# A 20-row bf16 product made 128 rows tall with zeros, and its results kept three groups ahead in four banks

### What is the reference?

```python
def _L0_gnn_ref(x, edge_index, edge_weight, wq, bq, ...):     # N = 3125 nodes, D = 256, E = 100000 edges
    q, k, v = linear(x, wq, bq), linear(x, wk, bk), linear(x, wv, bv)
    src, dst = (edge_index[0], edge_index[1])
    scores = jnp.sum(q[dst] * k[src], axis=-1) * scale
    scores = scores + (edge_weight[:, None] @ we + be)[:, 0]
    seg_max = jax.ops.segment_max(scores, dst, num_segments=n)
    exp_s = jnp.exp(scores - seg_max[dst])
    denom = jax.ops.segment_sum(exp_s, dst, num_segments=n)
    attn = exp_s / jnp.maximum(denom[dst], 1e-12)
    out = jax.ops.segment_sum(v[src] * attn[:, None], dst, num_segments=n)
    x = layer_norm(x + out + linear(x, ws, bs), g1, b1)
    ffn = linear(jax.nn.gelu(linear(x, w_ff1, b_ff1)), w_ff2, b_ff2)
    return layer_norm(x + ffn, g2, b2)
...
    x = x + _L0_gnn_ref(_layernorm(x), edge_index, edge_weight, ...)
    x = x + _L0_ffn_ref(_layernorm(x)[None], ...)[0]          # a layer of 32 experts, one for each node
```

### What does the change do?

The product of the distances reads all 128 partitions: rows 20 to 127 of both of its operands are zeros. The first memset of the rows is new, and the loads of the rows wait for it. The distances are issued three groups ahead, and each group of four in turn has its own bank (2, 3, 6, 7); before, they were two ahead in banks 2 and 3. The computed values are the same.

```diff
-        dist_rhs = sb("dist_rhs", [GC * DIST, GC * LO], BF16)
+        dist_rhs = sb("dist_rhs", [P, GC * LO], BF16)
...
-        dist_rows = view(LOADG * CHUNK)[0:GC * DIST, :].bitcast(BF16).rearrange("p (s c) -> p s c", s=2)
+        dist_rows = view(LOADG * CHUNK).bitcast(BF16).rearrange("p (s c) -> p s c", s=2)
...
+        DIST_AHEAD = 3
+
+        def dist_bank(j):
+
+            return bank[(2, 3, 6, 7)[j % STAGES]]
...
             sp.wait_ge(terms_stored, 16 * SUB * SBLK)
+            sp.wait_ge(ones_set, 2)
             load_rows(0, 0)
...
+            nc.gpsimd.memset(dist_rows[:, :, :], 0.0).then_inc(ones_set, 1)
+            pool.wait_ge(ones_set, 1)
             nc.gpsimd.memset(dist_rows[0:2 * GC, :, :], 1.0).then_inc(ones_set, 1)
...
             def columns(g, j, i):
-                s, q = j % 2, j % STAGES
+                q = j % STAGES
...
-                    ins = nc.scalar.activation(Ys[:, q, k, :], bank[2 + s][:, k * LO:(k + 1) * LO], ACT.Relu,
+                    ins = nc.scalar.activation(Ys[:, q, k, :], dist_bank(j)[:, k * LO:(k + 1) * LO], ACT.Relu,
                                                scale=nval_tab[:, bass.ds(i, 1)])
...
-            pe.wait_ge(ones_set, 1)
+            pe.wait_ge(ones_set, 2)
...
-            def distances(g, s, j, loads):
+            def distances(j, loads):
...
-                mm(bank[2 + s][:, 0:GC * LO], dist_rows[:, j // LOADG, c:c + CHUNK], dist_rhs[:, :], start=True,
+                mm(dist_bank(j)[:, 0:GC * LO], dist_rows[:, j // LOADG, c:c + CHUNK], dist_rhs[:, :], start=True,
                    stop=True).then_inc(dist_done, 1)
 
-            distances(0, 0, 0, 1)
-            distances(1, 1, 1, 1)
+            for j in range(DIST_AHEAD):
+                distances(j, 1)
...
-                    if k == SUB and not (isinstance(i, int) and i == TURNS - 1 and j >= BODY - 2):
-                        distances(g + 2, s, (j + 2) % BODY, i + 1 + (j + 2) // BODY)
+                    if k == SUB and not (isinstance(i, int) and i == TURNS - 1 and j >= BODY - DIST_AHEAD):
+                        distances((j + DIST_AHEAD) % BODY, i + 1 + (j + DIST_AHEAD) // BODY)
```

### Where does the old version spend its time?

How to read it: one execution, slowest core, us unless ns; L and a number is a source line. 1 busy time by engine, 2 the same in 40 slices (tenths; PEclk the granted TensorE clock), 3 DMA queues, 4 the chain that set the end, 5 groups by cost and what they waited for, 6 DMA issues and landing times.

```text
span 1754.7 us, 41101 instructions
## 1 busy us (share of the span) xinstructions
PE 1625.4 (93%) x9862; PEld 1295.7 (74%) x9862; DVE 1073.4 (61%) x2995; ACT 944.5 (54%) x2928; POOL 722.0 (41%) x1148
## 2 busy tenths in 40 slices
PE   6979999999999999999789999999999998993786
PEld 5967777777777777777578888888888877982454
DVE  6825777777777777777655555555555546986222
ACT  4747888888888888888533333333333333540111
POOL 0036666666666666666211111101111103761554
PEclk9989999999999999999899999999999998995988
DMA  8252333333333333333631221122221130123663
GB/s 186 65 143 74 96 94 95 95 94 95 95 95 94 95 95 94 95 94 94 155 90 72 73 72 73 77 79 79 79 77 72 67 89 7 62 67 91 196 179 103
DMA packets 215820, 164.28 MB, mean 94 GB/s; under 512 B 41024, under 2 KB 207885, under 8 KB 212548
## 3 DMA queue, kind: packets, MB, share of 16 engines
q1 hardware_dynamic: 184826, 96.77, 20.9%
q0 software_dynamic: 16544, 57.40, 9.2%
q10 hardware_dynamic: 14400, 9.55, 1.9%
HBM read 82.33 MB, written 85.50 MB: 96 GB/s over the span
## 4 chain that ended last, share of the span: by engine, by line
PE 86%; DMA 4%; DVE 3%; issue 2%; another core or an unknown queue 2%; ACT 2%; POOL 1%; ACTq 0%; POOLq 0%; DVEq 0%
PE bank L1480 31%; PE bank L1513 16%; PE bank L1501 12%; PE bank L1464 9%; PE bank L1520 3%; PE bank L1545 3%; PE bank L1401 3%; PE bank L1553 2%; DMA arena<-rows_dram,arena 2%; PE bank L1406 1%; PE bank L1408 1%; DMA arena<-adj,gidx 1%; PE bank L1384 1%; PE bank L1602 1%
## 5 line engine op out<-in xcount | busy, mean ns | idle before, releaser
L820 ACT ACTIVATE arena<-bank,tables 128x128 f32<-128x128 f32 x2048 | 585.4, 369 | 125.4 <-PE bank L1464 125.0
L1480 PE MATMUL bank<-arena 128*125 128x128 f32 x4096 | 584.0, 286 | 1.1 <-ACT arena L820 1.1
L1480 PEld LDWEIGHTS bank<-arena 128*125 128x125 f32 x4096 | 486.4, 187 | 117.3 <-issue 115.8
L654 POOL TENSOR_SCALAR arena<-iota_row,held 128x125 f32<-128x125 f32 x768 | 464.4, 617 | 236.3 <-PE bank L1480 214.3
L1143 DVE SCALAR_TENSOR_TENSOR arena<-arena,tables,bank 125x128 f32<-125x128 f32 x1023 | 350.9, 343 | 191.8 <-PE bank L1480 185.8
L1513 PE MATMUL bank<-V,arena 125*125 125x256 f32 x1250 | 296.9, 382 | 5.6 <-ACT arena L846 5.6
L846 ACT COPY arena<-bank 125x500 f32<-125x500 f32 (+1 forms) x175 | 90.8, 533 | 379.0 <-PE bank L1520 379.0
L1117 DVE TENSOR_TENSOR arena<-iota_row,tables 128x250 f32<-128x250 f32 x640 | 266.5, 417 | 9.0 <-issue 8.8
L1513 PEld LDWEIGHTS bank<-V,arena 125*125 125x125 f32 x1250 | 223.7, 189 | 38.1 <-ACT arena L846 10.3
L674 POOL COPY gidx<-arow 125x1 uint32 (+1 forms) x25 | 37.5, 1499 | 458.1 <-DVE wk_sb L1184 458.1
L1184 DVE CUSTOM_DVE_ANT_0 arena<-arena 125x3200 f32<-125x3200 f32 x25 | 87.3, 3493 | 222.6 <-ACT arena L829 222.6
(11 more groups left out here) (239 smaller groups left out, 1598.8 us busy)
## 6 DMA issues: line engine op xcount, KB each, us to landing
adj<-arena SPq DMA_DIRECT2D x512, 125.0 KB
q_dram<-arena ACTq DMA_DIRECT2D x25, 125.0 KB
wq_sb<-q_dram SPq DMA_DIRECT2D x25, 125.0 KB, 7.8
rows_dram<-tables SPq DMA_DIRECT2D x25, 125.0 KB
rows_dram<-x SPq DMA_DIRECT2D x25, 125.0 KB
arena<-term_rows SPq DMA_DIRECT2D x192, 8.0 KB
V<-in_x SPq DMA_DIRECT2D x5, 560.0 KB
tables<-in_x SPq DMA_DIRECT2D x5, 560.0 KB
```

The lines of the kernel that those rows point to most:

```text
L654: ins = nc.gpsimd.tensor_scalar(Xs[:, j % STAGES, k, :], iota_row[:, 0:TILE], held[:, h, c:c + 1], None, ALU.is_equal)
L820: ins = nc.scalar.activation(Ys[:, q, k, :], bank[2 + s][:, k * LO:(k + 1) * LO], ACT.Relu, scale=nval_tab[:, bass.ds(i, 1)])
L1480: ins = mm(o, Xs[:, j % STAGES, k, :], Ys[:, j % STAGES, k, :], start=(k % SUB == 0), stop=(k % SUB == SUB - 1))
```

### How fast was the old version?

| | before |
|---|---|
| time, median of 3 | 1762.24 us (1760.01 to 1762.26) |
| profiled execution | 1756.44 us, span 1754.7 us |
| PE, PEld busy | 1625.4 us (93%), 1295.7 us (74%) |
| DVE, ACT, POOL busy | 1073.4 us (61%), 944.5 us (54%), 722.0 us (41%) |
| L1480, the products | 4096 passes, 584.0 us busy, mean 286 ns |
| L1464, the distances | 512 matmuls, 197.0 us busy, mean 385 ns |
| L820, the columns | 2048 activations, 585.4 us busy, 125.4 us idle before them |

### What was predicted before the run?

TensorE bounds the loop at 1.39 us a group; without the break 1.14, with stores and row loads 1.23: (1.39 - 1.23) x 512 = 82 us off 1762, about 1680 us. No range given; 31 us gain if stores bind, 1765 us at worst.

### Faster or slower?

Faster: a run takes 2.9% less time than it did.

| | before | after |
|---|---|---|
| time, median of 4 | 1761.12 us (1759.87 to 1762.26) | 1710.26 us (1707.7 to 1712.19) |
| ratio | | 0.971 (0.9694 to 0.9727) |
| span of the profiled execution | 1754.7 us | 1709.2 us |
| stores issued, first to last | 142.9 to 862.2 us | 143.4 to 811.0 us |
| one group, from the stores between 160 and 700 us | 1.39 us | (699.2 - 160.0) / 418 = 1.29 us |

The kernel is 51 us faster. The whole gain is in the adjacency loop, since the attention behind it begins 50.0 us earlier. Over 512 groups, 0.096 us a group is 49 us.

What follows compares the result with a forecast made beforehand.

Steps and rivals of the forecast that it cites:

- about 0.25 us in each of the 512 groups: Adjacency loop: switching between 20-row and 128-row products twice a group loses 0.25 us, up to 128 us in all.
- the prediction had 1.14: TensorE, adjacency loop: eight passes at 0.92 us plus distances at about 0.22 make 1.14 us a group instead of 1.39.
- The strongest doubt in the prediction: Adjacency loop: f32/bf16 type change makes the gap; loop stays at 1.39 us, memsets add, 1765 us; no chance given.
- the part of keeping ScalarE fed: Adjacency loop: ScalarE needs 1.13 us a group for its activations; the third group ahead in four banks keeps it fed.
- 1.23 us a group and so 82 us: Adjacency loop: a group falls from 1.39 to 1.23 us, over 512 groups 82 us off 1762.
- the 31 us that it gave for stores that bind hard: Adjacency stores: if they bind hard at 1.33 us a group, a gain of 31 us remains; no chance given.
- 125 KB at 109 GB/s, 1.17 us: Adjacency stores: 125 KB a group moved at 109 GB/s makes a group cost 1.17 us.
- The 95 GB/s that it gave these stores: Adjacency stores before the change: 125 KB a group move at 95 GB/s, with densest stretches reaching 116.
- Its step from 1.17 to 1.23: Adjacency loop: row loads share the stores' queue, so it took 1.23 us a group rather than 1.17.

### Why was the prediction right, and where it missed?

**The main cause: the 20-row product broke TensorE's stream.** The kernel took 1710.26 us in place of 1761.12. In the loop that builds the adjacency table, one bf16 product that multiplied over 20 rows (the distances) stood among f32 products of 128 rows. The prediction said that this cost about 0.25 us in each of the 512 groups, and that the same product with zero rows up to 128 would not. That held, at 0.30 us. With the 128 rows alone, the look-ahead left as before, the kernel took 1704.58 us, 0.9678 (0.9655 to 0.97) of the time before. With the look-ahead alone it took 1760.49 us, 0.9999 (0.9986 to 1.0012). A distance product went from 0.32 to 0.22 us of the chain of waits and eight passes of the product behind it from 1.07 to 0.87, so TensorE's work fell from 1.39 to 1.09 us a group; the prediction had 1.14, as it took the eight passes for 0.92. The weight load behind the distances had waited 0.23 us, and afterwards did not. The granted clock was 1.00 in this stretch before and after.

**It is not the type, and the cost comes in one step.** The strongest doubt in the prediction was that the change between f32 and bf16 made the gap. The types are the same in all kernels here, and the gap went, so it was not that. With 64 rows the kernel took 1760.66 us, with the very pieces of before (0.32 and 1.07 us); with 96 rows, in a single execution, the pieces were 0.22 and 0.88 us, as with 128. So the break lies between 64 and 96 rows. The Trainium skill, page TensorEngine Tiling (Array Packing), section Tiling Modes, lists 32-row and 64-row tiles beside the whole array and says that a change of mode drains TensorE; that 20 and 64 rows cost the same and 96 nothing agrees with it. No record of these runs names the mode of a product, so this last link is argued and not shown.

**The look-ahead did nothing.** The prediction gave the third group of distances ahead the part of keeping ScalarE fed. The kernel without it was as fast as the one with it, or a trifle faster (0.9678 against 0.971, in intervals that just overlap).

**The step that missed is what a group would cost once TensorE no longer set the pace.** The prediction took 1.23 us a group and so 82 us; it was 1.29 us, and 51 us came off. That lies between its forecast and the 31 us that it gave for stores that bind hard. It had named the stores of the table to DRAM, but priced them by bytes (125 KB at 109 GB/s, 1.17 us) and not by the time for which they hold a buffer. (The 95 GB/s that it gave these stores counts the row loads in; 125 KB every 1.39 us is 92.) From issue to landing a store took 3.60 us at the median and up to 4.68; with the 1.13 us of sums and waits around it, four buffers make a loop that reached 5.36 us for four groups, or 1.34 a group, in its slower rounds. Before the change the stores landed a little sooner (3.35 us at the median, 4.21 at most), and the 5.56 us of TensorE's work for four groups covered them. VectorE's waits for stores went from 7 to 198 between 160 and 800 us. With eight buffers in place of four, and nothing else changed, they fell to 2 and the kernel took 1680.38 us, 0.9557 (0.9532 to 0.9583): 30 us of what had been forecast lay there. A group was then 1.23 us, the very number of the prediction, but only with a change that it did not have. Its step from 1.17 to 1.23 for the row loads in the same queue was not worked out, so that the number was met exactly is in part luck.

**What stays beyond that is the queue.** With eight buffers an issue of a store took 819 ns instead of 264 and TensorE waited 57 times for row loads behind the stores, at up to 111 GB/s and 0.3 of the DMA engines. When each store was issued as 112 and 13 partitions, the same bytes moved at up to 230 GB/s. So what holds the rate is how a transfer of 125 partitions is spread. The Trainium skill, page DMA: Bandwidth & Descriptors, section Why a DMA increments its semaphore by 16 and not by 1, says that a transfer uses the largest number of engines, at most 16, that divides the slowest dimension of both of its sides. By this an estimate for 125 partitions is 5 of 16 engines, or 0.31, and the trace agrees roughly: 0.35 busy from 300 to 312 us after the change, row loads included. The semaphores agree too, with five late updates for a store of 125 partitions. The split gained no time in itself (1709.82 us). A landing took 1.46 us after the second issue, and VectorE's waits for stores fell from 74.2 to 45.4 us, but two issues a group brought SyncE's queue to 1.30 us a group. Whether both limits can be lifted together was not tried, nor was the split beside eight buffers.

### What carries over to other kernels?

A product over few rows among products over 128 can cost far more than its columns: look at whether the weight load behind it sits idle, and try zero rows if it does. Before an engine is sped up, put beside its pace every loop of a fixed number of buffers, here landing and compute over four groups, and allow for a landing that takes longer once the transfers come faster. Here the longest stores before, of 4.21 us, left 0.2 us to spare in four groups, and almost no wait showed. A flat transfer rate at a fraction of the DMA engines can be a sign that the partition count spreads badly.

### What did the runs show of the hardware that I had not expected?

- The break costs the same at 20 and at 64 rows, 1.39 us a group against 1.09, and is nil at 96 (1.10 us).
- With more stores under way, the issuer itself slowed: the issue of one store grew from 264 to 819 ns.
- The landing of a store of the same size took 3.35 us at the median with a group every 1.39 us, 3.60 at 1.29 and 5.00 at 1.23 with eight buffers.
- The stores of 125 partitions stayed at 111 GB/s or less in the slices of 0.3 us from 300 to 312 us, while 112 and 13 partitions reached 230 GB/s for the same bytes.
- The faster stores were worth nothing here, as they took twice the issues: 16 issues lasted 8.71 us.
